# Gated cross-attention block: normalising the attention per pair, a rearranged prelude, and a second score pass four samples behind the first

### What is the reference?

```python
def _L0_xattn_ref(memory, query, b, seq_len):        # B=32, S=128, 16 heads of 8
    k_mem, v_mem = jnp.split(memory, 2, axis=2)
    logits = einsum('bhqd,bhkd->bhqk', Q * dh**-0.5, Kh) + b
    logits = logits + MASK_VALUE * (1.0 - valid)[:, None, None, :]
    weights = softmax(logits)
    return einsum('bhqk,bhkd->bhqd', weights, Vh)
...
x = x + tanh(g_xattn) * _L0_xattn_ref(ctx, _layernorm(x), b, seq_len)
x = x + tanh(g_ffn) * _L0_ffn_ref(_layernorm(x), ...)   # 8 LoRA experts, top 2
```

### What does the change do?

The results of a pair are copied, transposed and divided together instead of sample by sample. The head layout changes so that each head has 16 columns (8 values and its sum). The quotient is written over the K part of KV, and X is added later, four samples at once. LEAD becomes 2 and LAG becomes 4. The DMA of the maxima is issued by SyncE instead of ScalarE. In the prelude the filling of the stack slots is cut in quarters and divided among GpSimd, VectorE and ScalarE, ScalarE also fills vpad, GpSimd makes the bias, and ScalarE normalises pair 1.

```diff
-        vpad = sb("vpad", [128, NV, CH * 137], F32)
-        o_rows = sb("o_rows", [128, 2, 256], F32)
-        rsum = sb("rsum", [128, 2, CH, G], F32)
-        o_norm = sb("o_norm", [128, 2, CH, G, DH], F32)
+        vpad = sb("vpad", [128, NV, CH * 128], F32)
+        o_rows = sb("o_rows", [128, 2, 512], F32)
+        rsum = sb("rsum", [128, 2 * H], F32)
...
-        LEAD = 3
-        LAG = 5
-        WEIGHTS_AT = PAIRS - LEAD
+        LEAD = 2
+        LAG = 4
+        FILL = 1024
+        WEIGHTS_AT = PAIRS - 3
         BATCHES = [(0, 2), (2, 4), (4, 8), (8, 12)] + [(n, n + 4) for n in range(12, B, 4)]
-        NNORM = 5
+        NNORM = 2
...
-        UNITS1 = (2, 0, 3, 1)
-        UNITS2 = (0, 2, 1, 3)
+        UNITS1 = (2, 3, 0, 1)
+        UNITS2 = (0, 1, 2, 3)
 
         def score_rows(u):
 
             a = 64 * (u // 2)
-            return slice(a, a + 64), 4 * (u % 2)
+            return slice(a, a + 64), u % 2
...
-            return (qk_t, bank[2], bank[3])[p] if p < LEAD else qk_t
+            return bank[2] if p == 1 else qk_t
...
+            def max_to_stack(p):
+                sp.wait_ge(s_mTc, p + 1)
+                c0 = 256 * (p % 2)
+                sp.dma_start(rows((p // 2) % SLOTS, MAX_ROW, c0, c0 + 256), max_rows[:, p % 2, :]
+                             ).then_inc(s_maxrow[p % 4], 16)
...
-            for q in range(PAIRS):
+            for q in range(PAIRS + 1):
                 if q % 2 == 0:
                     if q // 2 + 4 < len(BATCHES):
                         load_kv(q // 2 + 4)
                     if q // 2 + 5 < len(BATCHES):
                         load_x(q // 2 + 5)
-                if LEAD <= q + 3 < PAIRS:
+                if q + 3 < PAIRS:
                     if (q + 3) % 2 == 0:
                         clear_max((q + 3) // 2)
                         bias_to_stack((q + 3) // 2)
-                    for i in range(PARTS):
-                        pair_to_stack(q + 3, i)
+                    pair_to_stack(q + 3, 0)
+                if 0 <= q - 1 < PAIRS:
+                    max_to_stack(q - 1)
+                if q + 3 < PAIRS:
+                    pair_to_stack(q + 3, 1)
+                    pair_to_stack(q + 3, 2)
...
-            pool.memset(pattern[:, :], 0.0).then_inc(s_place, 1)
-            pool.wait_ge(s_pow, 1)
+            bias_places()
             power(0)
-            bias_places()
+            bias_sum()
             power(1)
-            ones_in_slot(1)
+            bias_split()
+            for k in range(4):
+                pool.memset(slot_words(1)[:, FILL * k:FILL * (k + 1)], ONES).then_inc(s_ones[1], 1)
+            permute_k(2)
             power(2)
-            pool.memset(identb[:, :], 0.0).then_inc(s_pool_const, 1)
-            permute_k(LEAD)
-            normalise(LEAD)
-            pool.wait_ge(s_pool_const, POOL_CONSTS - 1)
+            normalise(2)
+            pool.memset(identb[:, :], 0.0).then_inc(s_identb, 1)
+            pool.wait_ge(s_identb, 1)
             pool.affine_select(out=identb[:, :], in_=identb[:, :], compare_op=ALU.not_equal, fill=1.0, base=0,
-                               pattern=[[-1, 128]], channel_multiplier=1).then_inc(s_pool_const, 1)
-            ones_beside_v()
+                               pattern=[[-1, 128]], channel_multiplier=1).then_inc(s_identb, 1)
+            first_rest(2)
+            permute_k(3)
+            normalise(3)
+            third_part(2)
+            pool.memset(bias_line[:, 512 * LINES:].bitcast(F32), 0.0).then_inc(s_blank, 1)
             pool.iota(first[:, :], pattern=[[-1, E]], base=E, channel_multiplier=0,
-                      allow_small_or_imprecise_dtypes=True).then_inc(s_pool_const, 1)
+                      allow_small_or_imprecise_dtypes=True).then_inc(s_first, 1)
             power(3)
-            ones_in_slot(2)
...
+            def fill(dst, value):
+
+                return act.activation(dst, half_neg[:, 0:1].to_broadcast([128, dst.shape[1]]), ACT.Copy, bias=value, scale=0.0)
+
+            def ones_in_slot(s, k):
+                fill(slot_words(s)[:, FILL * k:FILL * (k + 1)], ONES).then_inc(s_ones[s], 1)
+
+            def zeros_in_vpad():
+                act.wait_ge(s_half, 1)
+                fill(vpad[:, :, :].rearrange("p n w -> p (n w)"), 0.0).then_inc(s_vzero, 1)
+
+            def ones_beside_v():
+                act.wait_ge(s_vzero, 1)
+                for c in range(CH):
+                    at = 128 * c + v_column(c) + DH
+                    act.activation(vpad[:, :, at:at + 97:32], half_neg[:, 0:4 * NV].rearrange("p (n g) -> p n g", n=NV),
+                                   ACT.Copy, bias=1.0, scale=0.0).then_inc(s_vone, 1)
+
+            def normalise_first(p):
+                act.wait_ge(s_add, 1)
+                for i in range(2):
+                    n = 2 * p + i
+                    act.activation(xhat[:, p % 2, i, :].rearrange("p (a d h) -> p a d h", a=2, d=DH),
+                                   X[:, n, :].rearrange("p (a h d) -> p a d h", a=2, d=DH), ACT.Identity,
+                                   bias=qadd[:, n:n + 1], scale=qmul[:, n:n + 1]).then_inc(s_xhat0, 1)
...
-            def copy_o(n):
-                act.wait_ge(s_pv, CH * (n + 1))
-                if n >= 2:
-                    act.wait_ge(s_oT, n - 1)
-                act.activation(o_rows[:, n % 2, :], o_acc[:, 0:256], ACT.Copy).then_inc(s_oc, 1)
+            def copy_o(p):
+                act.wait_ge(s_pv, 2 * CH * (p + 1))
+                if p >= 2:
+                    act.wait_ge(s_oT, p - 1)
+                act.activation(o_rows[:, p % 2, :], o_acc[:, :], ACT.Copy).then_inc(s_oc, 1)
...
-            def max_to_stack(p):
-                act.wait_ge(s_mTc, p + 1)
-                c0 = 256 * (p % 2)
-                act.dma_start(stack[MAX_ROW:MAX_ROW + STEP * (ROWS - 1) + 1:STEP, (p // 2) % SLOTS, :, c0:c0 + 256],
-                              max_rows[:, p % 2, :]).then_inc(s_maxrow[p % 4], 16)
...
-                c0 = 128 if c == CH - 1 else 0
+                c0 = 256 * (n % 2) + 128 * (c // 2)
                 for j in range(G):
                     mm = pe.matmul(o_acc[32 * j:32 * j + 32, c0:c0 + 128], v_window(n, UNITS2[c], j),
-                                   probs[:, i % 4, j * 128:(j + 1) * 128], start=(c in (0, CH - 1)),
-                                   stop=(c >= CH - 2))
+                                   probs[:, i % 4, j * 128:(j + 1) * 128], start=(c % 2 == 0),
+                                   stop=(c % 2 == 1))
                 mm.then_inc(s_pv, 1)
 
-            def transpose_o(n):
-                pe.wait_ge(s_oc, n + 1)
-                if n >= 1:
-                    pe.wait_ge(s_norm, NNORM * (n - 1) + 4)
-                for i in range(2):
-                    mm = pe.transpose(o_t[:, i * 128:(i + 1) * 128], o_rows[:, n % 2, i * 128:(i + 1) * 128], ident[:, :])
+            def transpose_o(p):
+                pe.wait_ge(s_oc, p + 1)
+                if p >= 1:
+                    pe.wait_ge(s_norm, NNORM * p)
+                for i in range(4):
+                    mm = pe.transpose(o_t[:, i * 128:(i + 1) * 128], o_rows[:, p % 2, i * 128:(i + 1) * 128], ident[:, :])
...
-            for p in range(2):
-                transpose_k(p)
-                transpose_q(p)
-                place_bias(p)
+            transpose_k(0)
+            transpose_q(0)
+            place_bias(0)
+            transpose_k(1)
+            transpose_q(1)
+            place_bias(1)
+            transpose_k(2)
+            transpose_q(2)
...
-            def add_attention(n, step):
-                o = NNORM * n
-                C3 = CH - 1
-                a = o_t[:, 0:128].rearrange("p (g w) -> p g w", g=G)
-                z = o_t[:, 128:256].rearrange("p (g w) -> p g w", g=G)
-                sums = a[:, :, 0:9 * C3].rearrange("p g (c w) -> p c g w", c=C3)
-                rs = rsum[:, n % 2, :, :]
-                on = o_norm[:, n % 2, :, :, :]
+            def add_attention(p, step):
+
+                heads = o_t[:, :].rearrange("p (i u w) -> p i u w", i=2, w=2 * DH)
                 if step == 0:
-                    dve.wait_ge(s_oT, n + 1)
-                    dve.reciprocal(rs[:, 0:C3, :], sums[:, :, :, DH]).then_inc(s_norm, 1)
-                elif step == 1:
-                    dve.reciprocal(rs[:, C3, :], z[:, :, DH]).then_inc(s_norm, 1)
-                elif step == 2:
-                    dve.wait_ge(s_norm, o + 2)
-                    dve.tensor_tensor(on[:, 0:C3, :, :], sums[:, :, :, 0:DH],
-                                      rs[:, 0:C3, :, None].to_broadcast([128, C3, G, DH]), ALU.mult).then_inc(s_norm, 1)
-                    dve.tensor_tensor(on[:, C3, :, :], z[:, :, 0:DH],
-                                      rs[:, C3, :, None].to_broadcast([128, G, DH]), ALU.mult).then_inc(s_norm, 1)
+                    dve.wait_ge(s_oT, p + 1)
```

(122 more changed lines are left out.)

184 lines of the change are left out of this document (73 added, 111 removed).

### What does the profiler show before the change?

How to read it: one execution, slowest core, us unless ns; L and a number is a source line. 1 busy time by engine, 2 the same in 40 slices (tenths; PEclk the granted TensorE clock), 3 DMA queues, 4 the chain that set the end, 5 groups by cost and what they waited for, 6 DMA issues and landing times.

```text
span 306.5 us, 8157 instructions
## 1 busy us (share of the span) xinstructions
PE 258.6 (84%) x2958; PEld 179.7 (59%) x2958; DVE 233.3 (76%) x763; ACT 168.0 (55%) x341; POOL 143.9 (47%) x273
## 2 busy tenths in 40 slices
PE   1535279999999999988998878899999999999884
PEld 0323144555555555544555447688888889898764
DVE  6969177899999998878673757888888797877431
ACT  3322026888888888877575784445354444424220
POOL 5577979778787877433331020505050505304020
PEclk9999999999999999999796899999999999999999
DMA  5499968687876775950000000010101010101011
GB/s 141 120 188 207 259 122 213 118 213 143 216 151 183 148 181 87 192 134 11 3 11 11 4 0 2 0 34 3 34 2 34 0 37 1 34 2 34 0 36 34
DMA packets 51583, 25.64 MB, mean 84 GB/s; under 512 B 8112, under 2 KB 51416, under 8 KB 51544
## 3 DMA queue, kind: packets, MB, share of 16 engines
q1 hardware_dynamic: 46864, 23.22, 34.5%
q10 hardware_dynamic: 4680, 1.91, 2.8%
HBM read 7.25 MB, written 2.10 MB: 31 GB/s over the span
## 4 chain that ended last, share of the span: by engine, by line
PE 45%; issue 23%; POOL 16%; DVE 9%; DMA 3%; ACT 2%; ACTq 1%; SPq 0%; POOLq 0%; DVEq 0%
PE bank L965 11%; PE bank L933 9%; PE bank L1019 8%; PE bank_max L1050 5%; POOL rest L523 4%; PE bank L975 3%; POOL x_part L560 2%; POOL rstd L556 2%; POOL base L572 2%; DVE negmax L1234 2%; PE bank L898 2%; PE bank L890 1%; DMA stack<-bias_line 1%; PE bank L939 1%; DVE xhat L1185 1%
## 5 line engine op out<-in xcount | busy, mean ns | idle before, releaser
L1234 DVE TENSOR_REDUCE negmax<-bank 128x4 f32<-128x512 f32 x128 | 86.1, 680 | 22.2 <-PE bank L933 21.2
L709 ACT ACTIVATE probs<-bank 128x512 f32<-128x512 f32 x128 | 75.1, 600 | 25.2 <-PE bank L939 22.1
L933 PE MATMUL bank<-stack 64*128 64x128 bf16 x512 | 54.0, 237 | 15.1 <-DVE negmax L1234 6.4
L965 PE MATMUL bank<-probs,vpad 128*32 128x128 f32 x1024 | 56.8, 295 | 5.2 <-POOL vpad L517 3.3
L933 PEld LDWEIGHTS bank<-stack 64*128 64x128 bf16 x512 | 30.8, 101 | 42.9 <-issue 20.2
L939 PE MATMUL bank<-stack 64*128 64x128 bf16 x512 | 52.8, 226 | 0.6 <-ACT probs L709 0.6
L1019 PE MATMUL bank<-u_part,b_part 128*128 128x512 f32 x192 | 52.0, 399 | 0.1
L767 ACT ACTIVATE h<-bank,bi_col 128x512 f32<-128x512 f32 x32 | 22.0, 689 | 45.5 <-PE bank L1019 45.4
L556 POOL TENSOR_TENSOR rstd<-veps,half_neg 128x4 f32<-128x4 f32 x8 | 8.1, 1017 | 70.8 <-DVE veps L1274 70.8
L1019 PEld LDWEIGHTS bank<-u_part,b_part 128*128 128x128 f32 x192 | 35.4, 188 | 8.5 <-ACT h L767 0.5
L965 PEld LDWEIGHTS bank<-probs,vpad 128*32 128x32 f32 x1024 | 21.0, 110 | 23.3 <-issue 10.8
(11 more groups left out here) (128 smaller groups left out, 428.0 us busy)
## 6 DMA issues: line engine op xcount, KB each, us to landing
stack<-part SPq DMA_DIRECT2D x90, 128.0 KB, 3.2
KV<-in_ctx_dram SPq DMA_DIRECT2D x6, 512.0 KB, 5.4
out_dram<-res SPq DMA_DIRECT2D x8, 256.0 KB, 2.3
X<-in_x_dram SPq DMA_DIRECT2D x7, 256.0 KB, 4.9
stack<-zerosb SPq DMA_DIRECT2D x8, 128.0 KB, 3.8
stack<-bias_line SPq DMA_DIRECT2D x8, 128.0 KB, 4.2
stack<-max_rows ACTq DMA_DIRECT2D x16, 64.0 KB, 3.8
KV<-in_ctx_dram SPq DMA_DIRECT2D x3, 256.0 KB, 5.5
```

The lines of the kernel that those rows point to most:

```text
L709: act.activation(probs[:, i % 4, :], sc2[i % 2][:, :], ACT.Exp).then_inc(s_exp, 1)
L933: mm = pe.matmul(sc1[i % 2][:, j * 128:(j + 1) * 128], stack[at, s, h0 + j, q0:q0 + 128], stack[at, s, h0 + j, 512 + q0:640 + q0], start=T ...
L965: mm = pe.matmul(o_acc[32 * j:32 * j + 32, c0:c0 + 128], v_window(n, UNITS2[c], j), probs[:, i % 4, j * 128:(j + 1) * 128], start=(c in (0 ...
L1234: dve.tensor_reduce(negmax[:, p % 2, n % 2, u * G:(u + 1) * G], bank_cols(sc1[i % 2]), AX.X, ALU.max, negate=True).then_inc(s_max, 1)
```

### What were the times without the change?

| what | value |
|---|---|
| time, median of 2 (range) | 312.39 us (311.82 to 312.95) |
| the profiled execution: its time / its span | 308.24 us / 306.5 us |
| TensorE matmul busy | 258.6 us (84%) |
| VectorE busy | 233.3 us (76%) |
| ScalarE busy | 168.0 us (55%) |
| GpSimd busy | 143.9 us (47%) |
| mean granted clock of TensorE | 0.983 of full speed |

### Did it help?

Slower: a run takes 3.7% more time than it did.

The kernel became slower: 318.75 us (median of 11 runs, 317.29 to 321.18) against 311.59 us (10 runs, 306.07 to 312.95). The ratio is 1.037, with a 95% interval of 1.031 to 1.044. Every run of the kernel before is shorter than every run of the changed kernel.

A forecast was written before the change was run, and what follows sets the result against it. VectorE (9.56 of 10 us busy) and TensorE (9.41) were taken as nearly full. Gains of 2 to 3 us in pairs, 4 in the prelude and 4.5 in the drain, less 1 for X, gave about 10 us: 302.5 us, range 293 to 312.

The forecast's parts named there:

- the strongest way to the other side: Score loop: with two samples of room, maxima land about 0.8 us late, TensorE waits every pair; 320 us without other gains.
- The drain: End of the attention: a lag shorter by one sample removes four chunk steps of 1.12 us, saving 4.5 us.
- The size of a late landing: Score loop: maxima needing 3.8 us from issue to landing would come about 0.8 us late with the shorter lag.
- VectorE's work: Normalisation in the score loop: 1.78 us a pair on VectorE become about 0.7 us, a gain of over 1 us.
- What of that comes through: Score loop: TensorE lets at most about 0.4 us of VectorE's gain through; 0.2 us over 13 pairs, 2 to 3 us.
- The prelude: Start: splitting the fills and sending three pairs ahead gives back about a third of 12.7 us lost, 4 us.
- The additions of X: Expert stage: eight additions of about 0.7 us on VectorE, mostly under TensorE's work, lose 1 us.

### Why was the prediction wrong?

The prediction was 302.5 us, with 293 to 312 us as its range; 318.75 us were measured. It named as the strongest way to the other side that the maxima land too late for a second pass four samples behind, with TensorE waiting in every pair and 320 us in all. The waits came, in seven of the 16 pairs. That the time came so near to 320 us is partly luck, since without any of these waits the kernel still took 316.86 us. Slower by over 2% had been given a chance of 0.11.

The outcome has two causes, and each of them is enough by itself.

The first is the largest thing in the trace: TensorE waits for the row maxima, 26.9 us in seven waits where it had none. From pair 6 to pair 15 the changed kernel takes 93.76 us in place of 70.18 us, 23.6 us more. With one constant changed in the kernel before (the second pass four samples behind instead of five) the time went from 309.46 to 325.70 us (ratio 1.071). In the changed kernel, the distance of five samples alone took away every such wait but the one behind the weights (mean pair 8.79 us for 10.42 us, 315.35 us in all). Issuing the DMA of the maxima from ScalarE alone halved the waiting (13.4 us, 313.25 us in all). With both, no wait for the maxima was left (mean pair 8.26 us).

The second is the rest of the change. With five samples of distance, the maxima issued from ScalarE and no wait for them, the kernel took 316.86 us, 1.038 times the kernel before (interval 1.030 to 1.046), where the whole change has 1.037. A pair takes 8.26 us for 7.80 us, the stretch from pair 15 to the end of the attention 59.07 us for 55.50 us, and what follows 129.27 us for 123.70 us. Only with ScalarE's copy of the results made per sample as well was the kernel no longer clearly slower than the kernel before (315.58 us, ratio 1.014, interval 0.997 to 1.032).

The two do not add up. Without the waits for the maxima the nine pairs take 74.32 us in place of 93.76 us, 19.4 us less, but 15.3 us of it are lost again before the attention ends (59.07 us for 43.82 us). The longer distance is part of that, 3.25 us where it alone was changed; the rest goes along with a granted clock of 0.88 in place of 1.00 there, and no run shows why it fell in the one and not in the other.

Step by step:

- **The drain.** The step said that four chunk steps of 1.12 us fall away, 4.5 us. The 1.12 us had been read where the granted clock was 0.72. In the kernel before, the shorter lag alone made the stretch from pair 15 to the end of the attention 3.25 us shorter. Above all the sum booked this gain without its price, which in the same run was 13.6 us from pair 6 to pair 15 (83.81 us for 70.18 us). In the kernel before, the maxima of a pair are issued at 87.78 us, take 3.8 us as a median (up to 5.5 us), and are wanted at 95.28 us, where the second pass of that pair begins; one sample earlier that is 91.32 us, 3.54 us after the issue. The prediction had the 3.8 us and named the danger, but put it at nothing in its sum. This is the step that failed first.
- **The size of a late landing.** The step said about 0.8 us a pair. In the kernel before with a lag of four the waits were 0.6 to 1.5 us; in the changed kernel 1.0 to 8.5 us. One reason is that the DMA is issued by SyncE behind copies and loads: in one pair the copy ended at 122.06 us and the issue came at 129.68 us. And a wait costs more than its own length where the granted clock falls: it was at the lower level for 6 to 7 us around the ends of the waits at 60.37 and 108.23 us, and the mean clock is 0.95 for 0.983. The three pairs of the changed kernel without such a wait, of 7.22, 7.46 and 7.95 us, each follow a long one and are no pace of their own, as the 8.26 us without any waits show.
- **VectorE's work.** The step said that 1.78 us a pair become about 0.7 us. They became 0.82 us. Right in size.
- **What of that comes through.** The step said 0.2 us a pair. With the waits for the maxima taken away by both undoings, a pair took 8.26 us, 0.46 us longer than before: the sign was wrong, and this step failed too. Nearly 1 us less work on VectorE did not shorten a pair. Half of the loss goes through ScalarE, whose copy of the results TensorE waits for at the start of a pair; it takes 0.60 us for a pair and took 0.38 us for a sample. Copying per sample again gave 8.04 us, 0.22 us less, which is the difference of the two copies. The other 0.24 us is argued only: four transposes of the results now stand together right behind that wait, where before two stood there and two in a place with room. No run separates them, nor the new layout of the heads.
- **The prelude.** The step said 4 us. Without a wait for the maxima in the way, pair 6 comes 5.4 to 5.5 us earlier (51.71 or 51.64 us for 57.12 us); with it, 2.9 us. The size was nearly right.
- **The additions of X.** The step said 1 us, mostly hidden under TensorE's work. A group of the expert stage takes 15.37 us in place of 14.58 us, in four groups, 3.2 us. Taking the addition of 0.675 us out of VectorE's program there brought 14.58 us back. It stood between two expert sums that TensorE waits for. The term was mis-sized, since a share of busy time says nothing on the place where an instruction stands.

What stays open: how much of the 7 us is waiting and how much is the clock; no run holds the clock and lets the waits be. With the distance of five samples and the maxima on ScalarE the last stage, from pair 15 to the end, is 9.1 us longer than before. Of this 3.2 us are the additions. The rest goes along with a lower clock in stretches from 137 us on, and the waits of TensorE ahead of them are for ScalarE's exp and normalisation, 1.9 us at most, and not for a DMA; that the clock is the cause is not shown.

### What carries over to other kernels?

Where two passes over the same data are linked by a way through several engines and a DMA, the distance between them is a budget: add up that way from the issue to the landing, and set it against the time of need at the new pace (here 3.8 us against 3.54 us), before booking what a shorter distance saves in the drain. A DMA that another engine waits for should not stand behind bulk loads in the program of the engine that issues it, and its room must be counted at the worst landing, not at the median (here 5.5 us and 3.8 us). Work taken off an engine helps only where that engine's last write is what releases the next step, and work moved elsewhere costs by where it stands, not by the busy share there. And when the largest wait of a trace has been taken away, measure the whole time again: here 26.9 us of waiting went and the median fell by 1.9 us.

### What was not expected of the hardware?

Small waits can go with a lower clock. In the kernel before with the shorter lag, waits for the DMA of at most 1.5 us, 6.9 us in all, went with 16 us of time, and the mean granted clock fell from 0.983 to 0.945. A single wait of 2.29 us for VectorE was followed by a clock of 0.57; a wait of 5.91 us early in the score loop by none below 1.00. The mean clock also differs between runs of one kernel: in seven runs of the kernel before, on one chip, 304.74 us went with a mean clock of 0.993 and 312.16 us with 0.956, a difference as large as that of the whole change. The lower clock need not follow a DMA at all: in the run that copied the results per sample, a stretch of 30 us at the end of the attention (157 to 187 us) had a mean clock of 0.58 with a DMA share of 0.01.
